# Attention phase: batch 0 gets a sequence of its own, with more banks, a second raw buffer and its two writes ahead of its two reads

**Profile.** The page is one execution under the profiler, slowest core; times in us unless marked ns, Lnnn a source line. Parts: engine busy times, 40 slices in busy tenths (PEclk is TensorE's granted clock), DMA queues, the critical chain, the costliest instruction groups (busy, mean ns, idle before and its releaser), DMA issues. The chain is left out here.

```text
span 2181.8 us, 39606 instructions
## 1 busy us (share of the span) xinstructions
PE 2002.1 (92%) x10172; PEld 1298.6 (60%) x10173; DVE 1190.1 (55%) x3444; ACT 918.1 (42%) x2097; POOL 712.1 (33%) x828
## 2 busy tenths in 40 slices
PE   6899999999897599999999799999999999868896
PEld 4555777777553245555555455567777775456674
DVE  5542333333476477777776355333333336658885
ACT  1111333333374256666665311133333336636553
POOL 4777333333401211111110077753333440011110
PEclk9999999999999689999999799999999999979998
DMA  9623333333263333333330352233333335400000
GB/s 315 204 103 123 111 109 109 109 109 109 91 184 95 116 117 118 118 118 117 116 97 25 139 159 106 108 128 109 109 109 107 111 97 175 138 0 11 20 20 30
DMA packets 122860, 239.32 MB, mean 110 GB/s; under 512 B 21527, under 2 KB 88471, under 8 KB 120343
## 3 DMA queue, kind: packets, MB, share of 16 engines
q1 hardware_dynamic: 94102, 159.70, 24.4%
q0 software_dynamic: 27648, 77.89, 9.5%
q10 hardware_dynamic: 992, 0.27, 0.1%
HBM read 127.95 MB, written 109.45 MB: 109 GB/s over the span
## 5 line engine op out<-in xcount | busy, mean ns | idle before, releaser
L774 POOL DMA_INDIRECT choices_out<-work x288 | 276.1, 959 | 436.0 <-DVE work L729 426.5
L657 PE MATMUL bank<-w,work 128*128 x1152 | 388.5, 460 | 1.1 <-ACT work L693 1.1
L674 PE MATMUL bank<-w,work 88*128 x1152 | 296.0, 379 | 0.0
L1306 DVE TENSOR_REDUCE work<-bank 128x1 f32<-128x384 f32 (+3 forms) x352 | 220.7, 637 | 109.0 <-PE bank L1048 108.3
L1219 ACT ACTIVATE work<-bank 128x512 f32<-128x512 f32 (+1 forms) x352 | 192.7, 555 | 161.2 <-PE bank L1080 158.0
L657 PEld LDWEIGHTS bank<-w,work 128*128 128x128 f32 x1152 | 195.7, 190 | 62.8 <-issue 1.6
L343 PE MATMUL bank<-work,w 128*128 128x512 f32 x440 | 206.2, 620 | 1.5 <-ACT work L408 0.8
L674 PEld LDWEIGHTS bank<-w,work 88*128 88x128 f32 x1152 | 195.6, 190 | 15.8
L693 ACT ACTIVATE work<-bank 128x256 f32<-128x256 f32 x288 | 110.4, 383 | 217.2 <-PE bank L642 198.3
L358 PE MATMUL bank<-ws,work 128*128 128x256 f32 (+1 forms) x768 | 193.8, 398 | 6.4 <-DVE work L606 6.4
L729 DVE COPY work<-bank 128x256 f32<-128x256 f32 x288 | 122.2, 424 | 122.7 <-PE bank L674 122.7
(11 more groups left out here) (238 smaller groups left out, 3320.2 us busy)
## 6 DMA issues: line engine op xcount, KB each, us to landing
work<-slots_in SPq DMA_DIRECT2D x288, 136.0 KB
work<-choices_out SPq DMA_DIRECT2D x64, 512.0 KB, 4.0
pieces<-work SPq DMA_DIRECT2D x96, 256.0 KB, 3.7
w<-pieces SPq DMA_DIRECT2D x64, 384.0 KB
w<-in_w SPq DMA_DIRECT2D x2, 5632.0 KB
w<-in_w SPq DMA_DIRECT2D x2, 2816.0 KB
choices_out<-work POOLq DMA_INDIRECT x288
X<-in_L_attn_x SPq DMA_DIRECT2D x8, 512.0 KB, 9.7
```

The costliest lines, as they stand in the source:

```text
L657: m = t.matmul(bank[2 + r % 2][:, 0:2 * I], xT[:, r % 2, k * P:(k + 1) * P], w13[:, k, bass.ds(expert[r] * (2 * I), 2 * I)], start=(k == 0 ...
L674: m = t.matmul(bank[6 + h][:, 0:E], hT[:, h, c * P:(c + 1) * P], w2[0:HK, c, bass.ds(expert[r - 2] * E, E)], start=(c == 0), stop=(c == 1))
L774: g.indirect_dma_start(YT[:, :], bass.IndirectOffsetOnAxis(yidx[:, (r - 2) % UNROLL:(r - 2) % UNROLL + 1], 0), ys[:, q, :], None).then_inc ...
L1306: v.tensor_reduce(nmx[:, n, hs[0]:hs[0] + len(hs)], max_bank(m, r)[:, 0:len(hs) * w].rearrange("p (h k) -> p h k", k=w), AX_X, ALU.max, ne ...
```

**Starting point.**

| | us |
|---|---|
| median of 3 runs | 2184.93 (2184.49 to 2185.77) |
| the profiled execution's own time | 2183.65 |
| its span | 2181.8 |
| PE busy over the span | 2002.1 (92%) |
| DVE, ACT, POOL busy | 1190.1, 918.1, 712.1 |
| granted clock of TensorE, mean | 0.964 |
| 686 to 719: PE, DVE, ACT, POOL busy | 17.20, 18.61, 6.28, 13.83 |
| 719 to 749: PE, DVE, ACT, POOL busy | 13.36, 6.22, 6.25, 5.60 |

**Computes.**

```python
x = x + _L0_attn_ref(_layernorm(x), Wq, bq, Wk, bk, Wv, bv, Wo, bo)

def _L0_attn_ref(x, ...):                    # H = 16 heads, D = 16
    q = rope(proj(Wq, bq)); k = rope(proj(Wk, bk)); v = proj(Wv, bv)
    attn = einsum('bhqd,bhkd->bhqk', q, k) * D ** -0.5
    attn = where(causal, -inf, attn)
    out = einsum('bhqk,bhkd->bhqd', softmax(attn), v)
    return einsum('bse,fe->bsf', out, Wo) + bo
```

**Patch.** Batch 0 no longer passes through slots. Each engine has a `first_batch` of its own in front of the loop, and the loop starts at slot -4 with batch 1. In it the two turns use banks 0 and 6, the four q and k projections banks 1 to 4, the two v halves banks 0 and 6 again. The raw half of k lies in a part of PT that is free then. VectorE computes the third pieces instead of GpSimd; only batch 0's statistics are taken ahead of its normalisation; SyncE issues both writes and then both reads. The output bias is added to a batch's rows by GpSimd one batch later than before, and in slot 1 to batches 0 and 1.

```diff
--- before.py
+++ after.py
@@ -943,7 +943,7 @@
         OFF = [0, 512, 896, 1152]
         GROUPS = B * SL
         LEAD = 2
-        FIRST = -8
+        FIRST = -4
         WORDS = H * T // 2
         QT, KTt = ([w[:, i, 0:WORDS].bitcast(BF16).rearrange("p (h t) -> p h t", t=T) for w in (w2, w13)] for i in range(2))
         VV = [w13[:, i, WORDS:WORDS + TILES * H * VW].rearrange("p (n h d) -> p n h d", h=H, d=VW) for i in range(2)]
@@ -963,6 +963,11 @@
 
         PIECE_OF = ((0, 0, 0, 2, 1, 1), (2, 1, 0, 0, 0, 1))
 
+        FIRST_QK, FIRST_XV = (bank[1], bank[2], bank[3], bank[4]), (bank[0], bank[6])
+
+        def raw_of(n, side):
+            return PT[:, 0, 0:2 * T].rearrange("p (o t) -> p o t", t=T) if n == 0 and side else raw
+
         def psT(i):
             return bank[i][:, :].bitcast(BF16)
 
@@ -1123,9 +1128,27 @@
                                      skip_group_check=True)
                 m.then_inc(s["wo"], 1)
 
+            def first_batch():
+                need(t, s["xn"], TILES)
+                for k in range(KT):
+                    for j in range(TILES):
+                        m = t.transpose(FIRST_XV[k][:, j * P:(j + 1) * P], xn[:, j, k * P:(k + 1) * P], ident[:, :])
+                    m.then_inc(s["xt"], 1)
+                need(t, s["xnT"], KT)
+                for i in range(4):
+                    for k in range(KT):
+                        m = t.matmul(FIRST_QK[i][:, :], wqkv[:, k, i * P:(i + 1) * P], xnT[:, k, :], start=(k == 0), stop=(k == KT - 1))
+                    m.then_inc(s["qk"], 1)
+                for i in range(2):
+                    for j in range(2):
+                        for k in range(KT):
+                            m = t.matmul(FIRST_XV[i][:, j * E:(j + 1) * E], xnT[:, k, (2 * i + j) * P:(2 * i + j + 1) * P],
+                                         wqkv[:, k, 2 * E:3 * E], start=(k == 0), stop=(k == KT - 1))
+                    m.then_inc(s["v"], 1)
+
             def slot(c):
                 g = c % SL
-                last, near, far = batch_of(c, -1), batch_of(c, 1), batch_of(c, 2)
+                last, near, far = batch_of(c, -1), batch_of(c, 1) if c >= 0 else None, batch_of(c, 2)
                 for r in range(NS):
                     if 0 <= c < GROUPS:
                         score_t(c, r)
@@ -1154,9 +1177,9 @@
                         project_out(last, c, (r - 3) // 4)
 
             t.wait_ge(s_init, INIT + 1)
+            first_batch()
+            value_bias()
             for c in range(FIRST, GROUPS + SL):
-                if c == FIRST + 1:
-                    value_bias()
                 slot(c)
 
         def attn_scalar(a):
@@ -1220,9 +1243,30 @@
                              exp_bank(c, r)[:, 0:len(hs) * w].rearrange("p (h q) -> p h q", q=w), ACT.Exp,
                              scale=float(D) ** -0.5).then_inc(s["pexp"], 1)
 
+            def first_batch():
+                for k in range(KT):
+                    need(a, s["xt"], k + 1)
+                    dst = xnT[:, k, :].rearrange("p (h t o) -> p h o t", h=2, o=2)
+                    src = FIRST_XV[k][:, :].rearrange("p (h o t) -> p h o t", h=2, o=2)
+                    for hf in range(2):
+                        ins = a.activation(dst[:, hf], src[:, hf], ACT.Copy)
+                    ins.then_inc(s["xnT"], 1)
+                for i in range(4):
+                    need(a, s["qk"], i + 1)
+                    a.activation(raw_of(0, i // 2)[:, i % 2, :], FIRST_QK[i][:, :], ACT.Identity, bias=bqk[:, i:i + 1]).then_inc(s["qkb"], 1)
+                for i in range(2):
+                    need(a, s["v"], i + 1)
+                    a.activation(VV[0][:, 2 * i:2 * i + 2, :, 0:D], FIRST_XV[i][:, :].rearrange("p (n h d) -> p n h d", h=H, d=D), ACT.Copy)\
+                     .then_inc(s["vb"], 1)
+                for side in range(2):
+                    for o in range(2):
+                        first_piece(0, side, o)
+                    for o in range(2):
+                        second_piece(0, side, o)
+
             def slot(c):
                 g = c % SL
-                last, near, far = batch_of(c, -1), batch_of(c, 1), batch_of(c, 2)
+                last, near, far = batch_of(c, -1), batch_of(c, 1) if c >= 0 else None, batch_of(c, 2)
                 for r in range(NS):
                     if 0 <= c < GROUPS:
                         exponentials(c, r)
@@ -1281,18 +1326,19 @@
                 u = 2 * n + side
                 need(v, s["qkb"], 4 * n + 2 * side + 2)
                 need(v, s["p2"], 4 * (u - 1))
-                v.tensor_tensor(turned[side][:, o:o + 1, :], raw[:, 1 - o:2 - o, :], sine, ALU.mult).then_inc(s["by_sin"], 1)
+                v.tensor_tensor(turned[side][:, o:o + 1, :], raw_of(n, side)[:, 1 - o:2 - o, :], sine, ALU.mult).then_inc(s["by_sin"], 1)
 
             def cosines(n, side, o):
                 u = 2 * n + side
                 need(v, s["by_sin"], 2 * u + 2)
-                v.tensor_tensor(raw[:, o:o + 1, :], raw[:, o:o + 1, :], cosine, ALU.mult).then_inc(s["by_cos"], 1)
+                half = raw_of(n, side)[:, o:o + 1, :]
+                v.tensor_tensor(half, half, cosine, ALU.mult).then_inc(s["by_cos"], 1)
 
             def rope(n, side, o):
                 u = 2 * n + side
                 need(v, s["by_cos"], 2 * u + o + 1)
                 half = turned[side][:, o, :]
-                v.tensor_tensor(half, raw[:, o, :], half, ALU.add if o else ALU.subtract).then_inc(s["rope"], 1)
+                v.tensor_tensor(half, raw_of(n, side)[:, o, :], half, ALU.add if o else ALU.subtract).then_inc(s["rope"], 1)
 
             def rest(n, side, o):
                 need(v, s["p0"], 2 * (2 * n + side) + o + 1)
@@ -1366,15 +1412,45 @@
                 if 0 <= c + LEAD < GROUPS:
                     split_maxima(c + LEAD)
 
-            for n in range(3):
+            def last_piece(n, side, o):
+                need(v, s["p1"], 2 * (2 * n + side) + o + 1)
+                v.tensor_tensor(piece[side][:, 2, o, :], turned[side][:, o, :], piece[side][:, 1, o, :], ALU.subtract).then_inc(s["p2"], 2)
+
+            def first_batch():
+                for o in range(2):
+                    sines(0, 0, o)
+                for o in range(2):
+                    cosines(0, 0, o)
+                for o in range(2):
+                    rope(0, 0, o)
+                for o in range(2):
+                    sines(0, 1, o)
+                for o in range(2):
+                    cosines(0, 1, o)
+                for o in range(2):
+                    rest(0, 0, o)
+                for o in range(2):
+                    rope(0, 1, o)
+                for o in range(2):
+                    last_piece(0, 0, o)
+                for o in range(2):
+                    rest(0, 1, o)
+                for o in range(2):
+                    last_piece(0, 1, o)
+
+            spread(0, 0)
+            spread(0, 1)
+            for j in range(TILES):
+                normal(0, j)
+            for n in (1, 2):
                 spread(n, 0)
                 spread(n, 1)
             v.wait_ge(s_w["turns"], 32)
+            first_batch()
+            need(v, s["bv"], 1)
+            v.tensor_tensor(bo[:, :], bank[7][:, 0:E], bo[:, :], ALU.add).then_inc(s["bo"], 1)
             for c in range(FIRST, GROUPS + SL):
                 slot(c)
-                if c == FIRST + 1:
-                    need(v, s["bv"], 1)
-                    v.tensor_tensor(bo[:, :], bank[7][:, 0:E], bo[:, :], ALU.add).then_inc(s["bo"], 1)
 
         def attn_gpsimd(g):
             s = at
@@ -1408,14 +1484,16 @@
                 ins = g.memset(VV[i][:, :, :, D:VW], 1.0)
             ins.then_inc(s_pool, 1)
             for c in range(FIRST, GROUPS):
-                near, far, farther = batch_of(c, 1), batch_of(c, 2), batch_of(c, 3)
+                near, far, farther = batch_of(c, 1) if c >= 0 else None, batch_of(c, 2), batch_of(c, 3)
                 if c % SL == 0 and near is not None:
                     last_piece(near, 1)
                 if c % SL == 1:
                     if farther is not None and c > 0:
                         spread(farther)
-                    if far is not None:
-                        add_bias(far)
+                    if c == 1:
+                        add_bias(0)
+                    if near is not None:
+                        add_bias(near)
                 if c % SL == 2 and far is not None:
                     last_piece(far, 0)
 
@@ -1445,8 +1523,12 @@
                 for i in range(4):
                     sp.dma_start(dst[i:STACK:4, :, :].rearrange("p h t -> p (h t)"), rows[i:STACK:4, :]).then_inc(stacked[side], 16)
 
+            for side in range(2):
+                write(0, side)
+            for side in range(2):
+                read(0, side)
             for c in range(FIRST, GROUPS):
-                near, far = batch_of(c, 1), batch_of(c, 2)
+                near, far = batch_of(c, 1) if c >= 0 else None, batch_of(c, 2)
```

**Effect.** Change in run time: -0.53%.

| | before | after |
|---|---|---|
| median of 5 runs each, us | 2184.93 (2181.08 to 2185.77) | 2173.32 (2171.59 to 2177.60) |
| ratio, 95% interval | | 0.9947 (0.9936 to 0.9959) |
| the profiled execution's own time / its span, us | 2183.65 / 2181.8 | 2177.60 / 2175.7 |
| first instruction of attention to first write, us | 32.8 | 25.3 |
| first write to first score matmul, us | 30.0 | 27.3 |

The kernel became faster by 0.53%, that is 11.6 us (0.41% to 0.64%, 9.0 to 14.0 us). The last four rows are taken from the timelines: attention begins at 686.37 and 687.10 us.

What follows compares the result with a forecast made beforehand. The prediction took batch 0's preparation to bound attention's entry, its transfers binding once the pieces came earlier, and TensorE the slots behind. First scores at about 736, 13 us earlier, gave 2184.9 - 13 = 2172 us, range 2167 to 2178.

Steps and rivals of the forecast that it cites:

- the entry sets the time: Entry of attention, 686.4 to 749.2 us: only batch 0's preparation sets the time; an earlier start moves the end nearly as much.
- the q pieces would be ready near 713 us and the k pieces near 716: Batch 0's preparation: q pieces at about 713 instead of 719.16, k pieces about 716, their write previously issued at 729.08.
- k's own raw buffer: Batch 0's k projection, which waited 4.48 us for raw: with its own raw half it follows at once, near 703.
- The v copies ahead of the pieces: Batch 0 on ScalarE: taking the v halves before the pieces holds VectorE back some 2 us.
- The sum of the transfers: Batch 0's writes and reads: write issue ends near 721, second lands near 724, reads share about 12 us, scores about 736.
- the output bias additions, four of them moved into slot 1: Slot 1: the four moved additions are GpSimd's and cost VectorE at most 1 us.
- 13 us earlier, 2172 us: First scores at about 736, 13 us earlier, taken off the whole time: 2184.9 - 13 = 2172 us.
- The way to the other side: First score slots: queued reads gain nothing, batch 1's preparation squeezed in, TensorE at low clock; near 2190 us; slower had 0.02.

**Why the prediction was right.**

The main cause of the measured gain: batch 0, whose preparation alone sets when attention's score slots can begin, reached its first score matmul 10.2 us sooner in one trace and 13.6 us sooner in another (52.6 and 49.2 us after attention's first instruction, instead of 62.8). All that follows is bound by TensorE and moves with it, but for 1.4 us that the later output bias additions cost. Two things bring the earlier start, and each was shown by putting back that part alone. Separate PSUM banks let projections and copies overlap: with all of them through one bank, in the same written-out order, the first write stood at 31.3 us instead of 25.3 and the kernel took 0.9968 of the time of before, not 0.9947. Both writes in front of both reads keep the DMA engines at work while the first write lands: with the old order SyncE waited 9.6 us for landings, the stretch from first write to first score was 29.95 us instead of 23.7 to 27.3 in five traces, and the kernel took 0.9965 of before. With the banks, the order, the raw buffer and the engine of the last pieces all put back, the gain was gone (1.0005).

Point by point:

- That the entry sets the time and what lies behind it moves by nearly as much: right. From first score to the end of attention it took 485.6 us before and 489.4 and 485.9 in two traces of after. Both of these hold 1.4 us that the change cost. Of the rest, the first trace lost some 2.3 us to two stretches at TensorE's low clock level (3.5 us at 0.51, and the last eight matmuls in 3.62 us instead of 1.97), and the second gained 1.2 us by a higher clock in the first slots; neither belongs to the change.
- That the q pieces would be ready near 713 us and the k pieces near 716: right, 712.4 and about 715.4 (attention itself began 0.7 us later in that trace).
- Why they would be: half right. The prediction put the earlier k turn down to k's own raw buffer (raw holds a projection with its bias for VectorE), as the k projection had waited 4.48 us for it. That wait was of k's second projection, and it was for the one bank: ScalarE could not empty the bank until raw was free. With separate banks the projection no longer waits, whatever raw does. With one raw buffer alone put back, the first write moved only from 25.3 and 25.5 to 25.9 us: VectorE waits 1.39 us ahead of the k turn and no longer 0.89 us ahead of the pieces. It is the banks that carry it: with all projections through one bank the first write came 6.0 us later. The v copies ahead of the pieces held VectorE back 0.89 us, not the 2 forecast.
- The sum of the transfers: the forecast had the second write landed near 724 us and both reads sharing 12 us, first score at 736. The reads took until 739.7 in the first trace and until 736.4 in the second. From 724 us that is 15.7 and 12.4 us against the 12 forecast. So the term was put at the fast end of a spread of some 3.6 us between traces of the same kernel, which no reading of one trace shows.
- That the output bias additions, four of them moved into slot 1, cost at most 1 us: wrong in place and size. What cost time were two slots 320 and 380 us behind the first score, where the additions, now one batch later, start on top of small VectorE operations that took 0.17 us before and take 0.65 beside them. That is 0.7 us each, 1.4 us together, in all seven traces with the additions moved; it is read from the traces, as no run put them alone back.
- 13 us earlier, 2172 us: 10.2 and 13.6 us in the traces, 11.6 us by the medians, 2173.32 us. That it came this close is in part luck: the time of the reads alone can differ by 3.6 us, and the 1.4 us of the bias additions stood in no term of the sum.
- The way to the other side, that reads behind both writes gain nothing and TensorE starts its scores at the low clock: it did not happen. Batch 1's q projections ended 10.3 and 6.7 us before the first score. The scores do start at the low level, but they did so before as well: the granted clock over the first 36 us of score slots was 0.76 before and 0.76 and 0.80 after.

Not isolated: the third pieces made by VectorE. Without GpSimd's step between ScalarE's last q piece and the write there pass 1.8 us instead of 3.7, which is read from traces that differ in more than this. The statistics of one batch ahead instead of three let TensorE's first turn start 5.1 us after attention's first instruction and not 7.0; no run put that back alone.

**What to carry to other kernels.**

A pipeline through one shared buffer that is harmless in a steady state is dear at its entry, where nothing else is there to fill the waits; the banks of the stages that have not begun are free then, and a written-out first turn can use them. When one queue issues writes and the reads that depend on them, issue all writes first: a wait for a landing blocks everything behind it in the queue. And before a difference of 3 us in one trace is put down to an edit, take a second trace of the unchanged kernel. Work moved to another slot on an engine that is not the bottleneck can still cost time: look at what it then stands beside, as the totals of two traces can hide 1.4 us.

**What the runs showed of the hardware.**

- Two reads of 1.5 MB each in flight, in transfers of 24 rows issued alike, took 15.5, 16.3, 16.5 and 19.1 us in four traces, at 261 GB/s and at 198 GB/s in the fastest and the slowest and at a DMA share of 0.75 in both.
- In one trace with 32 rows a transfer instead of 24 that share rose to 0.93, but the rate was 227 GB/s and the reads took 16.4 us: more busy DMA engines did not make them faster. Writes of the same bytes ran at 301 to 303 GB/s over their window, its start included, in all five.
- The same sixteen matmuls of 128x512, split in the same way by copies, ran one group of four at the low clock in the trace of one kernel (3.78 us, then 1.98) and three groups in the trace of another, with the same eight transposes of TensorE ahead of them.
- VectorE's CAST and TENSOR_TENSOR of 128x16 took 0.17 us alone and 0.65 us each beside GpSimd's additions of 128x256.
